# A Mamba layer's skip term: from GpSimd's multiply and add to a diagonal matmul in the heads' PSUM bank

## What was changed

The skip term is now four matmuls per slot: a block of 128 channels of `x_act` is the stationary operand, a 128 x 128 diagonal of half of D the moving one, and they open the accumulation in `INTRA` that the heads' matmuls continue. GpSimd's `skip` and `add_skip` and ScalarE's copy `x_tok` are gone, with the waits on them, and `finish` adds `INTRA` to the scaled part from the state directly. VectorE builds the diagonals once at the start.

```diff
-                sp.dma_start(d_row[:, l, :], row_on_all(d["D"][l], HEADS)).then_inc(S["weights_loaded"], 16)
-            for tile_, name in ((norm_w, "norm_w"), (cw, "conv_w"), (cb, "conv_b"),
+            for tile_, name in ((norm_w, "norm_w"), (d_col, "D"), (cw, "conv_w"), (cb, "conv_b"),
...
                 pe.wait_ge(S["y3_ready"], a.slots())
                 pe.sem_inc(passed["pe"], 1)
+
+                for m in range(XM):
+                    nc.tensor.matmul(INTRA[:, m * P:(m + 1) * P], x_act[a.q][:, m, a.i, :], d_diag[:, a.l, m, :], start=(m == 0), stop=False,
+                                     skip_group_check=True)
                 for h in range(HEADS):
-                    mm = nc.tensor.matmul(INTRA[:, h * HD:(h + 1) * HD], mix[:, h, :], x_dt[:, h, :], start=True, stop=True)
+                    mm = nc.tensor.matmul(INTRA[:, h * HD:(h + 1) * HD], mix[:, h, :], x_dt[:, h, :], start=False, stop=(h == HEADS - 1),
+                                          skip_group_check=True)
                 mm.then_inc(S["intra_done"], 1)
...
                     if drain:
-                        pe.wait_ge(S["x_copied"], a.slots())
                         pe.wait_ge(S["xdt_ready"], a.slots())
                         turn_y(before)
...
-            def copy_x(a):
-                act.wait_ge(S["x_turned"], a.slots())
-                nc.scalar.copy(x_tok[a.u][:, :], TURN[:, :]).then_inc(S["x_copied"], 1)
+            def copy_b(a):
                 if a.e == 0:
                     act.wait_ge(S["cb_done"], a.slots())
                     nc.scalar.copy(b_tok[a.pair][:, :], MISC[:, 3 * P:4 * P]).then_inc(S["b_copied"], 1)
...
-                nc.scalar.activation(x_tok[a.u][:, :], y[a.u][:, :], ACT.Square, accum_out=ssq[a.u][:, :]).then_inc(S["squared"], 1)
+                nc.scalar.activation(y_sq[:, :], y[a.u][:, :], ACT.Square, accum_out=ssq[a.u][:, :]).then_inc(S["squared"], 1)
...
-            def add_skip(a):
-                pool.wait_ge(S["skip_ready"], a.slots())
-                pool.wait_ge(S["y1_ready"], a.slots())
-                nc.gpsimd.tensor_tensor(x_skip[a.u][:, :], x_skip[a.u][:, :], y[a.u][:, :], ALU.add).then_inc(S["y2_ready"], 1)
-
-            def skip(a):
-                pool.wait_ge(S["x_copied"], a.slots())
-                nc.gpsimd.tensor_tensor(x_skip[a.u][:, :], x_tok[a.u][:, :], d_half[:, a.l, :, :].rearrange("p h e -> p (h e)"), ALU.mult)\
-                    .then_inc(S["skip_ready"], 1)
...
             def times_dt(a, begun=True):
-                dve.wait_ge(S["x_copied"], a.slots())
+                dve.wait_ge(S["x_turned"], a.slots())
...
             def finish(a):
-                dve.wait_ge(S["y2_ready"], a.slots())
+                dve.wait_ge(S["y1_ready"], a.slots())
                 dve.wait_ge(S["intra_done"], a.slots())
                 dve.sem_inc(passed["dve"], 1)
-                nc.vector.tensor_tensor(y[a.u][:, :], INTRA[:, :], x_skip[a.u][:, :], ALU.add).then_inc(S["y3_ready"], 1)
+                nc.vector.tensor_tensor(y[a.u][:, :], INTRA[:, :], y[a.u][:, :], ALU.add).then_inc(S["y3_ready"], 1)
...
-                nc.vector.tensor_scalar(d_half[:, l, :, :], d_row[:, l, :].unsqueeze(2).broadcast_to([P, HEADS, HD]), 0.5, None, ALU.mult)
+                for m in range(XM):
+                    nc.vector.tensor_scalar(d_diag[:, l, m, :], ident[:, :], d_col[:, l, m:m + 1], 0.5, ALU.mult, ALU.mult)
```

More of the change, by code:

```diff
@@ L124, in mamba_layers @@
         dt_most = sb("dt_most", [P, LAYERS, HEADS])
-        d_row = sb("d_row", [P, LAYERS, HEADS])
-        d_half = sb("d_half", [P, LAYERS, HEADS, HD])
+        d_col = sb("d_col", [P, LAYERS, XM])
+        d_diag = sb("d_diag", [P, LAYERS, XM, P])
         upto = sb("upto", [P, P])
@@ L150, in mamba_layers @@
         b_tok = two("b_tok", [P, P])
-        x_tok = two("x_tok", [P, DIN])
-        x_skip = two("x_skip", [P, DIN])
+        y_sq = sb("y_sq", [P, DIN])
         x_dt = sb("x_dt", [P, HEADS, HD])
@@ L169, in mamba_layers @@
             chunk_proj chunk_in bc_placed halo_in halo_out conv1 conv2 conv3 chunk_tanh chunk_act
-            z_done x_turned cb_done span_done z_tanh_ready z_gated x_copied b_copied span_ready skip_ready xdt_ready xend_ready rise_ready
-            masked mix_ready inter_done y1_ready y2_ready intra_done y3_ready y_ready squared r0_ready r_ready y_turned yT_ready out_done out_used
+            z_done x_turned cb_done span_done z_tanh_ready z_gated b_copied span_ready xdt_ready xend_ready rise_ready
+            masked mix_ready inter_done y1_ready intra_done y3_ready y_ready squared r0_ready r_ready y_turned yT_ready out_done out_used
             state_in decayed state_out res_ready out_stats_ready out_mv_ready out_var_ready out_rstd_ready""".split()
@@ L175, in mamba_layers @@
         block = ctx.enter_context(nc.Block())
-        N_LOADED = 16 * (3 * LAYERS + 8)
+        N_LOADED = 16 * (2 * LAYERS + 9)
         by_image = X[:, :, :].rearrange("p (b c) d -> p b c d", c=TPB)
@@ L448, in _ @@
             last = At(TPB, -1)
-            pe.wait_ge(S["x_copied"], last.slots(1))
             pe.wait_ge(S["xdt_ready"], last.slots(1))
@@ L549, in _ @@
             tanh_z(first, False)
-            copy_x(first)
+            copy_b(first)
             spans(first)
@@ L574, in chunk @@
                     tanh_z(to_come)
-                    copy_x(to_come)
+                    copy_b(to_come)
                     if a.i == 1:
@@ L664, in _ @@
             keep_halo(first)
-            skip(first)
             rises(first.next())
@@ L674, in chunk @@
                     to_come = a.next()
-                    add_skip(a)
                     if a.e == 1:
                         decay_state(a)
-                    skip(to_come)
                     to_end(to_come)
@@ L2260 @@
         "A_log": g["L0_conv_A_log"].reshape(-1),
-        "D": g["L0_conv_D"],
+        "D": np.repeat(g["L0_conv_D"], HD, axis=1).reshape(LAYERS, XM, P).transpose(2, 0, 1),
         "ident": np.eye(P, dtype=np.float32),
```

## What the kernel has to compute

```python
xs = xBC[..., :D_INNER].reshape(B, L, NHEADS, HEADDIM)       # after convolution and silu
_, ys = jax.lax.scan(step, s0, (dA, dt, xs, Bm, Cm))         # state-space recurrence
y = ys.swapaxes(0, 1) + d_skip[:, None] * xs                 # the skip term: one D per head
y = y.reshape(B, L, D_INNER) * jax.nn.silu(z)
y = y * jax.lax.rsqrt(jnp.mean(y * y, axis=-1, keepdims=True) + EPS) * nw
return jnp.einsum('bld,cd->blc', y, wo)
```

## Baseline

| | |
|---|---|
| median of three runs | 5074.4 us |
| profiled execution, its own time | 5074.7 us |
| its span in the trace | 5072.9 us |
| PE busy | 4069.3 us (80%), 16373 instructions |
| PEld busy | 2520.9 us (50%) |
| DVE busy | 3060.6 us (60%) |
| ACT busy | 1340.8 us (26%) |
| POOL busy | 1928.0 us (38%) |
| granted TensorE clock, whole span | 0.898 |

### Profiler output for the unedited kernel

How to read it: one execution, slowest core, us unless ns; L and a number is a source line. 1 busy time by engine, 2 the same in 40 slices (tenths; PEclk the granted TensorE clock), 3 DMA queues, 4 the chain that set the end, 5 groups by cost and what they waited for, 6 DMA issues and landing times. The chain is left out here.

```text
span 5072.9 us, 53422 instructions
## 1 busy us (share of the span) xinstructions
PE 4069.3 (80%) x16373; PEld 2520.9 (50%) x16373; DVE 3060.6 (60%) x4585; ACT 1340.8 (26%) x2497; POOL 1928.0 (38%) x1382
## 2 busy tenths in 40 slices
PE   6999999999999998899978322204888759999999
PEld 3555555555555554466655222102444436666666
DVE  5667676767676767444545799996777722222122
ACT  3444444444444443222222000000000012222222
POOL 3555455545555554000000398825787500000000
PEclk9999999999999999999967655556998879999999
DMA  3000000000000000111100100010001110000000
GB/s 100 5 5 5 5 5 5 7 5 5 5 5 5 5 5 5 40 46 37 29 7 0 66 17 0 0 8 6 7 7 7 5 34 13 8 8 8 8 8 12
DMA packets 91647, 71.14 MB, mean 14 GB/s; under 512 B 34326, under 2 KB 85338, under 8 KB 90970
## 3 DMA queue, kind: packets, MB, share of 16 engines
q1 hardware_dynamic: 80090, 65.10, 4.5%
q0 software_dynamic: 11264, 2.91, 0.9%
HBM read 49.88 MB, written 9.44 MB: 12 GB/s over the span
## 5 line engine op out<-in xcount | busy, mean ns | idle before, releaser
L1933 PE MATMUL se_b<-se_spread,se_is_lane 128*128 128x512 f32 (+1 forms) x1056 | 466.3, 582 | 112.6 <-DVE se_spread L1856 112.6
L2221 DVE SCALAR_TENSOR_TENSOR m_z<-m_by,m_gate_in,m_z 128x256 f32<-128x256 f32 x256 | 123.9, 484 | 672.9 <-PE m_by L2133 672.9
L624 POOL TENSOR_TENSOR x_skip<-x_tok,d_half 128x512 f32<-128x512 f32 x129 | 164.1, 1272 | 781.5 <-ACT x_tok L518 781.5
L2124 PE MATMUL m_bh<-m_tokT,gs_w 128*128 128x512 f32 x1024 | 453.5, 596 | 0.0
L2133 PE MATMUL m_by<-gs_w,m_hid 128*128 128x256 f32 x2048 | 452.5, 379 | 0.0
L2133 PEld LDWEIGHTS m_by<-gs_w,m_hid 128*128 128x128 f32 x2048 | 386.6, 190 | 65.3 <-issue 15.3
L745 DVE SCALAR_TENSOR_TENSOR x_act<-raw,cw,x_act 128x512 f32<-128x512 f32 x396 | 368.8, 932 | 44.4 <-ACT x_act L473 35.0
L1933 PEld LDWEIGHTS se_b<-se_spread,se_is_lane 128*128 128x128 f32 x1056 | 204.0, 208 | 306.7 <-issue 306.7
L269 PE MATMUL bank<-hT,w_in 128*128 128x512 f32 x660 | 309.9, 609 | 26.4 <-DVE z_gate L760 26.4
L2189 ACT ACTIVATE m_hid<-m_bh,gs_b 128x512 f32<-128x512 f32 x256 | 175.9, 687 | 509.2 <-PE m_bh L2124 509.2
L2124 PEld LDWEIGHTS m_bh<-m_tokT,gs_w 128*128 128x128 f32 x1024 | 194.0, 191 | 223.4 <-issue 220.8
(11 more groups left out here) (335 smaller groups left out, 7754.8 us busy)
## 6 DMA issues: line engine op xcount, KB each, us to landing
m_w<-in_W SPq DMA_DIRECT2D x32, 512.0 KB, 4.2
bc_act<-bc SPq DMA_DIRECT2D x132, 64.0 KB, 2.1
X<-in_x SPq DMA_DIRECT2D x8, 1024.0 KB, 11.0
out<-X SPq DMA_DIRECT2D x16, 512.0 KB
gs_edge<-in_edges SPq DMA_DIRECT2D x1, 4096.0 KB
te_b_word<-in_edges SPq DMA_DIRECT2D x1, 4096.0 KB, 22.3
gs_w<-in_W SPq DMA_DIRECT2D x8, 512.0 KB
se_src_row<-gs_src_rows,se_src_at POOLq DMA_INDIRECT x176
```

The source lines that it names most:

```text
L1933: mm = nc.tensor.matmul(bank[i][:, 0:w], is_lane[u][:, c, :], row[:, o:o + w], start=False, stop=False, skip_group_check=True)
L2124: mm = nc.tensor.matmul(bank_h[g % 2][:, :], w1[:, e, k, m * P:(m + 1) * P], tokT[:, k, :], start=(k == 0), stop=(k == KC - 1))
```

## Forecast, written ahead of the run

TensorE was taken to set the pace of the state-space stage. Added matmuls 134 us, less 30 us of waits from GpSimd's lateness and 20 us at ScalarE's waits, gave 84 us more, so 5158 us, range 5115 to 5195 us.

## Timing with the edit

The edit cost 1.9% of the run time.

The changed kernel takes 5172.6 us (median of four runs, 5167.7 to 5175.7) against 5074.0 us: a ratio of 1.0193, 95% interval [1.0176, 1.0211], or 98.6 us slower. That lies in the range of the prediction, 14.6 us above its 5158 us.

A forecast was written before the change was run, and what follows sets the result against it.

The forecast's parts named there:

- TensorE bounds the state-space stage: First 1.9 ms, 128 slots: TensorE, busy 736.5 us of 800, sets the pace; work removed elsewhere helps only where it waits.
- The price of the matmuls, 134 us: TensorE's stream: eight added records per slot at 0.131 us busy time each, 1.05 us a slot, about 134 us over 128 slots.
- The time given back, 50 us: TensorE's waits in the state-space stage: 30 us from GpSimd's lateness going, 20 us from the waits on ScalarE.
- TensorE's waits for the output bank: Lines 301 and 302, 24.4 us in 105 slots: expected to go with the lateness of GpSimd's sum, 30 us over the stage.
- ScalarE's round trips: Lines 309 and 286: TensorE fills a bank, ScalarE empties it, TensorE wants it back; only a quarter given back, 20 us.
- the new matmuls stand ahead of the trip, not inside it: TensorE's waits on ScalarE, lines 309 and 286: the added matmuls precede the bank's trip, so only a quarter, 20 us, returns.
- The strongest way to be not slower: Lighter ScalarE and GpSimd shorten every round trip; nearly all 154 us idle goes, about 5060 us; within 0.2% 0.05, faster 0.05.
- VectorE did run faster beside a quieter GpSimd: State-space stage: VectorE may run a little faster with less GpSimd work, but isn't the limit; no size given.

## Looking back

### Why the prediction was right in direction and in its total, and wrong in both of its terms

The main cause: the change puts four fp32 matmuls per slot into the stream of the engine that sets the pace, at a place where that engine is not waiting. They cost 0.89 us a slot, 114 us over 128 slots. With the four matmuls alone taken out of the changed kernel, it took 5058.6 us, 0.9966 of the kernel before; the difference to the changed kernel, 115 us, is their price. In the trace TensorE is idle as long without them as with them (17.0 and 16.9 us in 16 slots), so none of their time went into a wait.

- TensorE bounds the state-space stage, so what is added to it, at the place where the change puts it, is paid and what is taken from GpSimd and ScalarE is hardly paid back. This held. GpSimd's busy time fell by 145 us in an 800 us stretch and the kernel became 98.6 us slower.
- The price of the matmuls, 134 us, was mis-sized by 20 us; it is 114. The prediction took busy time per record (0.131 us for 128 columns; 0.132 measured). Busy time counts the end of a group that the next group overlaps; from start to start the eight records take 0.89 us, 0.111 each. The start-to-start distances that were already in the trace before, 3.52 us for the eight records of 512 columns and 1.78 us for the eight of 256, give 0.114 us on the same straight line, and so 117 us.
- The time given back, 50 us, was mis-sized by about 35; it is 114 - 98.6 = 15 us (18 us by the fall of TensorE's idle time in the trace, 2.3 us in 16 slots). The prediction expected TensorE's waits for the output bank (24.4 us in 105 slots) to go with GpSimd's lateness. They fell to 13.9 us in 100 slots, and of the 30 us over the stage about 11 came: in two of 16 slots the wait went from about 1.2 to 0.54 us, and the others stayed. What is left is a trip that GpSimd has no part in: the output's matmuls fill the bank, the residual on VectorE waits 0.51 us for them and empties it, and TensorE wants it back; the 0.5 us stand there just the same in the kernel with the matmuls and the skip term left out. Of the 20 us expected at ScalarE's round trips, about 5 came: per slot the wait for bank LO, which a projection fills and ScalarE empties, went from 0.40 to 0.365 us, and the wait ahead of the gate's projection stayed at 0.24 us.
- Those two errors have the same sign and partly cancel: 134 - 50 = 84 us predicted, 114 - 15 = 99 us measured. That the total came within 15 us is partly luck: with one term alone put right the sum would have been 5138 or 5193 us, further off, though still in the range of 5115 to 5195 us.
- The step "the new matmuls stand ahead of the trip, not inside it" is the one that the outcome hangs on. With the same matmuls issued after the next slot's transposes of x, between the moment TensorE fills a bank and the moment it wants it back, the kernel took 5081.3 us, a ratio of 1.0009 [1.0000, 1.0019]: 93 of the 115 us were hidden, most of them in waits that TensorE had anyway (it was idle 6.5 us in 16 slots in place of 16.9).
- The strongest way to be not slower, that lighter ScalarE and GpSimd would shorten every round trip, did not happen. With the matmuls added and nothing dropped the kernel took 5177.2 us, 1.0199 of the kernel before; with the work dropped as well, 1.0193. Dropped work and added matmuls claim the same waits, so the 17 us that the dropped work is worth by itself are mostly not there beside the matmuls.
- VectorE did run faster beside a quieter GpSimd, as the prediction allowed: its convolution step took 859 ns in place of 938. As said there, it was not the limit; whatever that brought is within the 15 us.

### What to carry to other kernels

On the engine that sets the pace, price added work by the distance from its start to the start of the next group, not by its busy time, and ask first whether it stands before or inside a wait. A wait that is a round trip (the engine fills a bank, another empties it, the first wants it back) is not shortened by lightening the other engine elsewhere, but it is room, here nearly free, for work that depends on neither end of it. When two parts of a change both claim the same wait, run each alone: here 17 us for the one became close to nothing beside the other.

### What the runs showed of the hardware

In this stream an fp32 matmul of 8 or 64 moving columns costs what one of 128 costs. From start to start, at a granted clock of 1.00, the sixteen records of 8 columns that project dt take 1.70 us in the kernel before (1966.59 to 1968.29), 0.106 us each; the heads' sixteen records of 64 columns take 1.73 us, 0.108 each, and the diagonal's eight of 128 columns 0.89 us, 0.111 each; cutting the diagonal to 64 columns left the kernel at a ratio of 1.0192. The trace of the changed kernel has one weight load of 128 columns for each record of the diagonal (800 and 800 from 200 to 1800 us). The Trainium skill, "TensorE: Matmul & The Clock Gate", section "LDWEIGHTS (loading the stationary operand)", gives the time of a load by the columns of the stationary operand alone, divided by 1.2 in ns; an estimate from it is 128/1.2 = 107 ns. The distance between records agrees with that number (106 to 111 ns); the records of the loads themselves are longer and overlap, 192 ns each on average for the diagonal's 128 columns, 185 ns for 128 columns over half of the partitions (line 300 of the changed kernel) and 134 ns for 64 columns (its line 349). That the load is what makes the floor was not isolated: no run here changed the stationary operand's columns.

VectorE's convolution step (128x512, lines 745 and 731) took 938 ns on average from 200 to 1800 us before the change and 859 ns after it; with the matmuls added and nothing dropped it took 937 ns. In the kernel before, the 52 of these operations that ran beside GpSimd's addition of the skip term averaged 1187 ns, and the 104 that ran beside no operation of GpSimd 752 ns.
